# Reciprocals of the softmax denominators taken of one copy, spread over the head's partitions by DMA through DRAM

## The chip, the cores and the metric

The kernel runs on one core of one Trainium2 chip. The metric is the device time of one execution in microseconds (us), the median of three runs. A core has five engines with queues of their own: TensorE (PE, matrix products), VectorE (DVE), ScalarE (ACT), GpSimd (POOL) and SyncE (SP, which here only issues DMAs). They meet through semaphores. SBUF and PSUM are the on-chip memories, with 128 partitions each; DRAM is the memory outside.

## The reference

The kernel computes one transformer layer in fp32, cross-attention and then a feed-forward network, for 64 sequences of 128 rows by 256 columns:

```python
q = layernorm(x) @ Wq + bq;  k = ctx @ Wk + bk;  v = ctx @ Wv + bv      # 16 heads of 16 columns
energy = einsum('nqhd,nkhd->nhqk', q, k);  energy = where(mask == 0, -1e20, energy)
attn = softmax(energy / sqrt(16), axis=3)
x = x + einsum('nhqk,nkhd->nqhd', attn, v).reshape(N, L, 256) @ Wo + bo
x = x + relu(layernorm(x) @ W1 + b1) @ W2 + b2                          # 256 -> 1024 -> 256
```

The softmax is what the change touches. Its numerators, exp of the shifted scores times v, and its denominator, the sum of the exps, are made by the same matrix product; the division is done afterwards.

## The kernel before, in words

The 64 sequences go in 32 groups of two (GB = 2, T = 256 rows). Each group passes through six stages, N (layer norm of x), A (projections q, k, v), B (scores and exps), C (second half of attention, division, output product, residual), G (feed-forward) and F (its end), each one step later than the stage before. So one step holds six stages of six different groups. Six steps are written out at the start, 26 run in a loop of two steps a turn, and five are written out at the end. The order of the work on each engine is fixed by the code of `run_step` for that engine; `alone` is a wait for a semaphore that in the loop compares with a register and counts itself.

TensorE splits each fp32 operand into a high and a low part and makes three passes (L626), so a product with 256 rows of output columns in two halves is 12 matmuls. It keeps three PSUM banks A, B and C for these products in turn.

The division. `v_ones` holds each value column beside a column of ones. The product of `attend` (L673) therefore leaves, for a head in 32 partitions of `attn_ps`, the 16 numerators in the even partitions and sixteen equal copies of the denominator in the odd ones. ScalarE copies this to `attn_raw` (L399). SP sends the even partitions to `numer` and the odd ones to `denom` (L268), both of 128 partitions by 512 columns. VectorE takes the reciprocal of `denom` in two instructions of 128x256 (`reciprocals`, L543), one before and one after the output of the keys (`keys_out`, L536). GpSimd multiplies (L329), splits the result into `attn_hi` (L332) and `attn_lo` (L335), and TensorE waits for both (semaphore `attn_split`) before the output product `o` (matmuls `bank_B<-wo_...`). Behind these three GpSimd does the small power `n_rstd` (L339), for which VectorE's `xn` (L498) waits, and the split of ctx (L343, L346).

SP's queue in a step: loads of the next group (L242 to L246), `x_res` (L262), numer and denom (L268), the store (L271), the mask rows (L283), two DMAs of q (L288) and two of k (L291). VectorE's queue after the second maximum (L505): `hid_lo` 0 to 2 (L515), `xn`, `hid_lo` 3, the values (L550), the residual sum (L605). TensorE's queue ends a step with: half 0 of the second feed-forward product, `o`, the shifted scores of sequence 1, and half 1 of the second product, for which `hid_lo` 3 must be done; the next step begins with the plain scores, which wait for ScalarE's exps (L392).

## Time and profile before

| | before |
|---|---|
| runs, median (lowest to highest) | 889.76 us (889.59 to 892.43) |
| profiled execution, its own time | 889.35 us |
| its span in the trace | 887.5 us |
| TensorE busy | 828.3 us, 93% |
| VectorE busy | 636.3 us, 72% |
| ScalarE busy | 428.9 us, 48% |
| GpSimd busy | 300.8 us, 34% |
| mean granted clock of TensorE | 0.988 of full speed |

The span runs from the first to the last instruction in the trace; the execution's own time is 1.85 us longer. An engine's busy time counts instructions that compute, not waits and not DMA issues. That an engine is busy does not make it the bound: what counts is who waits for it. Instants below are microseconds from the start of the span.

### The profile page before, as it was taken

How to read it: one execution, taken by the hardware profiler on the slowest of the kernel's cores; microseconds unless marked ns; L12 is line 12 of the kernel's file. 1: busy time of each engine (PE TensorE's matmuls, PEld its weight loads, DVE VectorE, ACT ScalarE, POOL GpSimd, SP SyncE). 2: the span in 40 equal slices, each digit the busy share in tenths (PEclk: the TensorE clock that was granted, in tenths of full speed). 3: DMA queues.
4: the chain of work that ended last, by engine and by line, in shares of the span. 5: the costliest groups of instructions: out<-in, count | busy, mean ns of one | idle time of the engine just before them, and what ended most of it. 6: DMA issues, size and time to landing. Idle time of an engine off the chain costs nothing.

```text
span 887.5 us, 29519 instructions
## 1 busy us (share of the span) xinstructions
PE 828.3 (93%) x11072; PEld 775.7 (87%) x11072; DVE 636.3 (72%) x1096; ACT 428.9 (48%) x775; POOL 300.8 (34%) x300
## 2 busy tenths in 40 slices
PE   4768999999999999999999999999999999999987
PEld 3657999999999999999999999999999999999886
DVE  5667777777777777777777877767687776776673
ACT  3235444555544455554455554445555444554542
POOL 5133323433332442333344233234333324432230
PEclk9699999999999999999999999999999999999999
DMA  7323322233332223332222333222233322222110
GB/s 245 98 79 93 103 75 80 83 87 90 102 99 64 78 77 102 90 102 80 78 81 78 90 102 102 72 78 84 84 90 102 101 64 79 74 72 62 49 49 24
DMA packets 66686, 76.41 MB, mean 86 GB/s; under 512 B 6608, under 2 KB 53584, under 8 KB 66400
## 3 DMA queue, kind: packets, MB, share of 16 engines
q1 hardware_dynamic: 65376, 75.46, 28.8%
q10 hardware_dynamic: 1280, 0.53, 0.2%
q8 instruction: 22, 0.36, 0.1%
q14 instruction: 8, 0.07, 0.0%
HBM read 32.91 MB, written 8.39 MB: 47 GB/s over the span
## 4 chain that ended last, share of the span: by engine, by line
PE 84%; issue 6%; ACT 5%; DMA 2%; DVE 2%; SPq 1%; POOL 1%; ACTq 0%; POOLq 0%; DVEq 0%
PE bank_B L626 21%; PE bank_A L626 20%; PE scores L639 17%; PE bank_C L626 15%; PE attn_ps L673 7%; ACT probs L392 4%; PE bank_C L683 2%; PE bank_A L683 1%; DMA w_raw<-in_wv 1%; DVE minus_max L505 1%; PE attn_ps L657 1%; DMA q_strips<-max_rows 1%; DMA k_strips<-k_sb 0%; DVE xnT_lo L510 0%; ACTq L218 0%
## 5 line engine op out<-in xcount | busy, mean ns | idle before, releaser
L505 DVE TENSOR_REDUCE minus_max<-scores 128x8 f32<-128x1024 f32 x128 | 150.7, 1219 | 109.6 <-PE scores L639 109.5
L392 ACT ACTIVATE probs<-scores 128x1024 f32<-128x1024 f32 x128 | 124.2, 1022 | 160.0 <-PE scores L639 160.0
L626 PE MATMUL bank_A<-w_hi,hid_lo 128*128 128x256 f32 x512 | 150.4, 294 | 1.1 <-DVE hid_lo L515 1.1
L626 PE MATMUL bank_A<-w_lo,hid_hi 128*128 128x256 f32 x512 | 144.6, 282 | 0.0
L626 PE MATMUL bank_A<-w_hi,hid_hi 128*128 128x256 f32 x512 | 144.5, 282 | 0.0
L329 POOL TENSOR_TENSOR numer<-numer,denom 128x512 f32<-128x512 f32 x32 | 41.2, 1287 | 303.6 <-DVE denom L543 303.6
L515 DVE TENSOR_TENSOR hid_lo<-hid,hid_hi 128x512 fp32r<-128x512 f32 x128 | 102.8, 824 | 47.4 <-ACT hid_hi L414 47.3
L543 DVE RECIPROCAL denom<-denom 128x256 f32<-128x256 f32 x64 | 111.1, 1738 | 2.5 <-DMA denom<-attn_raw 2.4
L639 PE MATMUL scores<-k_strips,q_strips 31*128 31x128 f32 x2048 | 77.2, 288 | 30.5 <-ACT probs L392 26.9
L626 PEld LDWEIGHTS bank_A<-w_hi,hid_lo 128*128 128x128 f32 x512 | 97.6, 191 | 5.5 <-DVE hid_lo L515 1.1
L639 PEld LDWEIGHTS scores<-k_strips,q_strips 31*128 31x128 f32 x2048 | 65.3, 191 | 40.9 <-issue 22.1
L626 PEld LDWEIGHTS bank_A<-w_lo,hid_hi 128*128 128x128 f32 x512 | 97.7, 191 | 0.0
L626 PEld LDWEIGHTS bank_A<-w_hi,hid_hi 128*128 128x128 f32 x512 | 97.6, 191 | 0.0
L414 ACT ACTIVATE hid_hi<-hid 128x512 fp32r<-128x512 f32 x128 | 80.8, 631 | 22.9 <-ACT hid L407 22.1
L399 ACT ACTIVATE attn_raw<-attn_ps 128x512 f32<-128x512 f32 x64 | 38.3, 598 | 88.6 <-PE attn_ps L673 86.2
L626 PE MATMUL bank_B<-x2T_hi,w_lo 128*128 128x256 f32 x256 | 75.7, 296 | 3.0 <-DVE x2T_lo L510 3.0
L639 PE MATMUL scores<-q_strips,k_strips 32*128 32x128 f32 x2048 | 75.1, 283 | 1.7 <-DMA q_strips<-max_rows 1.7
L626 PE MATMUL bank_B<-x2T_lo,w_hi 128*128 128x256 f32 x256 | 72.4, 283 | 0.0
L626 PE MATMUL bank_B<-x2T_hi,w_hi 128*128 128x256 f32 x256 | 72.3, 282 | 0.0
L639 PEld LDWEIGHTS scores<-q_strips,k_strips 32*128 32x128 f32 x2048 | 63.0, 186 | 10.6 <-DMA q_strips<-max_rows 2.3
L673 PE MATMUL attn_ps<-probs,v_ones 128*32 128x128 f32 x2048 | 70.9, 280 | 0.4 <-ACT probs L392 0.4
L673 PEld LDWEIGHTS attn_ps<-probs,v_ones 128*32 128x32 f32 x2048 | 53.1, 111 | 8.6 <-ACT probs L392 0.6
(98 smaller groups left out, 2108.9 us busy)
## 6 DMA issues: line engine op xcount, KB each, us to landing
x_in<-in_x SPq DMA_DIRECT2D x32, 256.0 KB, 2.6
ctx_in<-in_ctx_t SPq DMA_DIRECT2D x32, 256.0 KB, 2.9
q_strips<-q_sb SPq DMA_DIRECT2D x64, 128.0 KB, 2.5
k_strips<-k_sb SPq DMA_DIRECT2D x64, 128.0 KB
x_res<-in_x SPq DMA_DIRECT2D x32, 256.0 KB, 2.6
numer<-attn_raw SPq DMA_DIRECT2D x32, 256.0 KB, 2.4
denom<-attn_raw SPq DMA_DIRECT2D x32, 256.0 KB, 2.5
out<-x_bias SPq DMA_DIRECT2D x32, 256.0 KB, 2.2
```

The lines of the kernel that those rows point to most:

```text
L329: nc.gpsimd.tensor_tensor(numer[:, :, :], numer[:, :, :], denom[:, :, :], ALU.mult).then_inc(attn_norm, 1)
L392: nc.scalar.activation(probs[:, half * 8:half * 8 + 8, :], scores[half][:, :, :], ACT.Exp, scale=SCORE_SCALE).then_inc(probs_done, 1)
L399: nc.scalar.activation(attn_raw[:, :, j * S:(j + 1) * S], attn_ps[:, :, :], ACT.Copy).then_inc(attn_out, 1)
L414: nc.scalar.activation(hid_hi[:, 2 * i:2 * i + 2, :], hid[i % 3][:, :, :], ACT.Copy).then_inc(hid_hi_done, 1)
L505: nc.vector.tensor_reduce(minus_max[:, half * 8:half * 8 + 8], scores[half][:, :, :], axis=AX.X, op=ALU.max, negate=True).then_inc(max_don ...
L515: nc.vector.tensor_tensor(hid_lo[:, 2 * i:2 * i + 2, :], hid[i % 3][:, :, :], hid_hi[:, 2 * i:2 * i + 2, :].bitcast(fp32), ALU.subtract).t ...
L543: nc.vector.reciprocal(denom[:, tile, :], denom[:, tile, :]).then_inc(recip_done, 1)
L626: ins = nc.tensor.matmul(out_ap, lhs(a, k), rhs(b, k), start=first and n == 0, stop=last and n == len(runs) - 1)
L639: ins = nc.tensor.matmul(scores[h // 8][:, h % 8, :], a, b, start=True, stop=True)
L657: nc.tensor.transpose(max_ps, minus_max[:, :], ident[:, :]).then_inc(maxT_mm, 1)
L673: ins = nc.tensor.matmul(attn_ps[32 * r:32 * r + 32, quad, :], v_ones[par][:, j, h, :, :].rearrange("p d a -> p (d a)"), probs[:, h, :], s ...
L683: ins = nc.tensor.transpose(BANK_OF[name][:, t, j * S:(j + 1) * S], src[:, j, t * P:(t + 1) * P], ident[:, :])
```

## The change

`denom` becomes a tile of 32 partitions by 128 columns. It gets one copy of each denominator: SP sends only partitions 1, 33, 65 and 97 of `attn_raw` (4 x 1024 numbers, 16 KB), and ahead of `numer` instead of behind it. VectorE takes one reciprocal of 32x128 at the place of the first of the two old ones; in the last two steps of stage C it stands ahead of `x2T_lo` where the old ones stood behind it. At the end of SP's step, behind the keys' DMAs and ahead of the next step's loads, SP waits for the reciprocal, writes it to a DRAM tensor `inverse_flat`, waits for that to land, waits for GpSimd's previous product, and issues two DMAs that read each row of the DRAM tensor for 16 partitions (2 KB each) into the new tile `inverse` (128 partitions by 512). GpSimd waits for these two instead of for the reciprocals.

```diff
--- before.py
+++ after.py
@@ -124,7 +124,9 @@
         minus_max, max_rows = sb("minus_max", [P, HEADS]), sb("max_rows", [HEADS, S])
         probs = sb("probs", [P, HEADS, S])
         attn_raw = sb("attn_raw", [P, QUADS, T])
-        numer, denom = sb("numer", [P, KT, T]), sb("denom", [P, KT, T])
+        numer, inverse = sb("numer", [P, KT, T]), sb("inverse", [P, KT, T])
+        denom = sb("denom", [HEADS * GB, S])
+        inverse_flat = nc.dram_tensor("inverse_flat", [4, QUADS, T], fp32).ap()
 
         attn_hi, attn_lo = sb("attn_hi", [P, KT, T], f32r), sb("attn_lo", [P, KT, T], f32r)
         x_res, x2 = sb("x_res", [P, GB, E]), sb("x2", [P, GB, E])
@@ -168,7 +170,7 @@
         max_rows_in, shifted_mm, probs_done, attn_mm, attn_out = sem("max_rows_in"), sem("shifted_mm"), sem("probs_done"), sem("attn_mm"), sem("attn_out")
         packed = sem("packed")
 
-        recip_done, attn_norm, attn_split, o_mm = sem("recip_done"), sem("attn_norm"), sem("attn_split"), sem("o_mm")
+        flat_in, inverse_in, recip_done, attn_norm, attn_split, o_mm = sem("flat_in"), sem("inverse_in"), sem("recip_done"), sem("attn_norm"), sem("attn_split"), sem("o_mm")
         res_bias, x2_done, x2_bias_done = sem("res_bias"), sem("x2_done"), sem("x2_bias_done")
         c_bn, c_ag, c_var_done, c_pow = sem("c_bn"), sem("c_ag"), sem("c_var_done"), sem("c_pow")
         x2n_done, x2T_mm, x2T_hi_done, x2T_lo_done = sem("x2n_done"), sem("x2T_mm"), sem("x2T_hi_done"), sem("x2T_lo_done")
@@ -264,8 +266,8 @@
 
                     alone(sp, sp_passed, attn_out, st.count("C", GB, GB))
                     alone(sp, sp_passed, attn_split, st.count("C", 2, 0))
-                    for half, dst in ((0, numer), (1, denom)):
-                        sp.dma_start(dst[:, :, :], attn_raw[half::2, :, :]).then_inc(packed, 16)
+                    sp.dma_start(denom[:, :], attn_raw[1::32, :, :]).then_inc(packed, 16)
+                    sp.dma_start(numer[:, :, :], attn_raw[0::2, :, :]).then_inc(packed, 16)
                 if st.has("F"):
                     alone(sp, sp_passed, y_done, st.count("F", 1, 1))
                     sp.dma_start(out_g[st.group("F")], x2_bias[st.parity("F")][:, :, :]).then_inc(out_stored[st.parity("F")], 16)
@@ -290,6 +292,15 @@
                     for b in range(2):
                         sp.dma_start(k_strips[par][0::2, b::2, :], k_sb[b * 64:b * 64 + 64, :, :]).then_inc(k_strips_in[par], 16)
 
+                if st.has("C"):
+                    alone(sp, sp_passed, recip_done, st.count("C", 1, 1))
+                    sp.dma_start(inverse_flat, denom[:, :]).then_inc(flat_in, 16)
+                    alone(sp, sp_passed, flat_in, st.count("C", 16, 16))
+                    alone(sp, sp_passed, attn_norm, st.count("C", 1, 0))
+                    for half in range(2):
+                        sp.dma_start(inverse[half::2, :, :], inverse_flat.rearrange("r (h k) t -> r h (k t)", h=2)[:, half, :]
+                                     .unsqueeze(1).to_broadcast((4, D, KT * T))).then_inc(inverse_in, 16)
+
             over_steps(sp, run_step)
             for stored in out_stored:
                 sp.wait_ge(stored, 16 * GROUPS // 2)
@@ -325,8 +336,8 @@
                     nc.gpsimd.tensor_tensor(x_res[:, :, :], x_res[:, :, :], bo_row[:, :, :].to_broadcast((P, GB, E)),
                                             ALU.add).then_inc(res_bias, 1)
                 if st.has("C"):
-                    alone(pool, pool_passed, recip_done, st.count("C", 2, 2))
-                    nc.gpsimd.tensor_tensor(numer[:, :, :], numer[:, :, :], denom[:, :, :], ALU.mult).then_inc(attn_norm, 1)
+                    alone(pool, pool_passed, inverse_in, st.count("C", 32, 32))
+                    nc.gpsimd.tensor_tensor(numer[:, :, :], numer[:, :, :], inverse[:, :, :], ALU.mult).then_inc(attn_norm, 1)
                     alone(pool, pool_passed, attn_norm, st.count("C", 1, 1))
                     alone(pool, pool_passed, o_mm, st.count("C", 1, 0))
                     nc.gpsimd.tensor_scalar(attn_hi[:, :, :], numer[:, :, :], 1.0, 1.0, ALU.mult,
@@ -538,9 +549,9 @@
                                                              op0=ALU.add, op1=ALU.mult)
                     ins.then_inc(k_out, 1)
 
-                def reciprocals(tile):
+                def reciprocals():
                     alone(dve, dve_passed, packed, st.count("C", 32, 32))
-                    nc.vector.reciprocal(denom[:, tile, :], denom[:, tile, :]).then_inc(recip_done, 1)
+                    nc.vector.reciprocal(denom[:, :], denom[:, :]).then_inc(recip_done, 1)
 
                 def values_out():
                     if st.k <= LAG["A"] + 1:
@@ -566,8 +577,8 @@
                     nc.vector.tensor_tensor(y[:, :, :], BANK_OF["f"][:, :, :], y[:, :, :], ALU.add).then_inc(y_done, 1)
                 if st.has("A"):
                     mask_out()
-                if st.has("C") and st.has("A"):
-                    reciprocals(0)
+                if st.has("C"):
+                    reciprocals()
                 if st.has("G"):
                     transposed_lo("G", "x2T", x2T_hi, x2T_lo, x2T_hi_done, x2T_lo_done)
                 if st.k == LAG["A"]:
@@ -577,10 +588,6 @@
                     weights_lo("w1", "w2")
                 if st.has("A"):
                     keys_out()
-                if st.has("C"):
-                    if not st.has("A"):
-                        reciprocals(0)
-                    reciprocals(1)
                 if st.has("N"):
                     par = st.parity("N")
                     alone(dve, dve_passed, x_loaded[par], st.count_alternate("N", 16, 16))
```

The order of SP's queue in the first step of the loop, from the keys' DMAs (`k_strips<-k_sb`) to the next step's loads. Before:

```order
L291 DMA k_strips<-k_sb 64x2x256 [waits k_out]
L291 DMA k_strips<-k_sb 64x2x256
L187 REGISTER_ALU
L242 ISA [waits xn_done,ctx_lo_done,keep_done,mask_row_done]
L242 DMA x_in<-in_x 128x2x256
L245 DMA ctx_in<-in_ctx_t 128x512
L246 ISA
L246 DMA mask_in<-in_mask 128x256
```

After the change:

```order
L293 DMA k_strips<-k_sb 64x2x256 [waits k_out]
L293 DMA k_strips<-k_sb 64x2x256
L189 REGISTER_ALU
L297 DMA inverse_flat<-denom 32x128 [waits recip_done]
L189 ISA
L301 DMA inverse<-inverse_flat 64x1x512 [waits flat_in,attn_norm]
L301 DMA inverse<-inverse_flat 64x1x512
L189 REGISTER_ALU
L244 ISA [waits xn_done,ctx_lo_done,keep_done,mask_row_done]
L244 DMA x_in<-in_x 128x2x256
L247 DMA ctx_in<-in_ctx_t 128x512
L248 ISA
L248 DMA mask_in<-in_mask 128x256
```

Three DMAs and three waits (`recip_done`, `flat_in`, `attn_norm`) have come between the keys and the loads of x, ctx and mask.

VectorE in the same step, from the first reciprocal to the next group's statistics (`n_stats`). Before:

```order
L526 TENSOR_SCALAR mask_row<-mask_in 4x256 [waits k_strips_in0]
L187 ISA
L543 RECIPROCAL denom<-denom 128x256 [waits packed]
L510 TENSOR_TENSOR x2T_lo<-bank_A,x2T_hi 128x512 [waits x2T_hi_done]
L536 SCALAR_TENSOR_TENSOR k_sb<-bank_C,bk_col,keep 128x256 [waits k_mm,keep_done]
L536 SCALAR_TENSOR_TENSOR k_sb<-bank_C,bk_col,keep 128x256
L543 RECIPROCAL denom<-denom 128x256 [waits packed]
L187 REGISTER_ALU
```

After the change:

```order
L537 TENSOR_SCALAR mask_row<-mask_in 4x256 [waits k_strips_in0]
L189 ISA
L554 RECIPROCAL denom<-denom 32x128 [waits packed]
L521 TENSOR_TENSOR x2T_lo<-bank_A,x2T_hi 128x512 [waits x2T_hi_done]
L547 SCALAR_TENSOR_TENSOR k_sb<-bank_C,bk_col,keep 128x256 [waits k_mm,keep_done]
L547 SCALAR_TENSOR_TENSOR k_sb<-bank_C,bk_col,keep 128x256
L189 REGISTER_ALU
```

One reciprocal of 32x128 stands where the first of 128x256 stood, and the second is gone, so `k_sb` is followed by the statistics at once.

## Rows read from the trace of the kernel before

**Rows 1.** Page, busy times: busy us, share of the span, instructions.
```profile
PE 828.3 (93%) x11072; PEld 775.7 (87%) x11072; DVE 636.3 (72%) x1096; ACT 428.9 (48%) x775; POOL 300.8 (34%) x300
```
**Rows 2.** Page, chain that ended last, by engine, share of the span.
```profile
PE 84%; issue 6%; ACT 5%; DMA 2%; DVE 2%; SPq 1%; POOL 1%; ACTq 0%; POOLq 0%; DVEq 0%
```
**Rows 3.** Waits of PE, 120 to 812 us: total us, times, longest.
```profile
PE scores L639 <- ACT probs L392: 17.4, 27, 0.7
PE scores L639 <- DMA q_strips<-max_rows: 0.2, 1, 0.2
```
**Rows 4.** Timeline of PE, one loop step: start, us, instruction [idle before <-releaser].
```profile
480.46 0.28 PE L626 MATMUL bank_B<-wo_hi,attn_lo 128*128 128x256 f32 x1
...
483.07 0.38 PE L626 MATMUL bank_A<-w_hi,hid_lo 128*128 128x256 f32 x1
...
485.36 0.84 PE L639 MATMUL scores<-k_strips,q_strips 31*128 31x128 f32 x20 [0.60 <-ACT probs L392]
```
**Rows 5.** Timeline of SP's queue, same step.
```profile
469.72 1.24 SPq L291 DMA_DIRECT2D k_strips<-k_sb  x2
471.88 0.39 SPq L242 DMA_DIRECT2D x_in<-in_x  x1
```
**Rows 6.** Timeline of DVE, same step.
```profile
466.23 1.74 DVE L543 RECIPROCAL denom<-denom 128x256 f32<-128x256 f32 x1
...
469.55 1.74 DVE L543 RECIPROCAL denom<-denom 128x256 f32<-128x256 f32 x1
...
476.15 1.28 DVE L515 TENSOR_TENSOR hid_lo<-hid,hid_hi 128x512 fp32r<-128x512 f32 x2
478.16 0.69 DVE L515 TENSOR_TENSOR hid_lo<-hid,hid_hi 128x512 fp32r<-128x512 f32 x1 [0.73 <-ACT hid_hi L414]
478.77 0.73 DVE L498 TENSOR_SCALAR xn<-x_in,n_mv,n_rstd 128x256 f32<-128x256 f32 x2
480.12 0.69 DVE L515 TENSOR_TENSOR hid_lo<-hid,hid_hi 128x512 fp32r<-128x512 f32 x1 [0.62 <-ACT hid_hi L414]
```
**Rows 7.** Page, DMA issues: KB each, median us from issue to landing.
```profile
denom<-attn_raw SPq DMA_DIRECT2D x32, 256.0 KB, 2.5
out<-x_bias SPq DMA_DIRECT2D x32, 256.0 KB, 2.2
mask_in<-in_mask SPq DMA_DIRECT2D x32, 128.0 KB, 3.3
```
**Rows 8.** Chain that ended last, 816 to 888 us: start, us, what.
```profile
830.24 1.78 DMA q_strips<-max_rows
```
**Rows 9.** Timeline of POOL, the loop step of rows 4.
```profile
471.47 1.28 POOL L329 TENSOR_TENSOR numer<-numer,denom 128x512 f32<-128x512 f32 x1 [9.39 <-DVE denom L543]
473.05 0.62 POOL L332 TENSOR_SCALAR attn_hi<-numer 128x512 fp32r<-128x512 f32 x1 [0.29 <-POOL numer L329]
473.85 1.28 POOL L335 TENSOR_TENSOR attn_lo<-numer,attn_hi 128x512 fp32r<-128x512 f32 x1 [0.18 <-POOL attn_hi L332]
475.09 0.70 POOL L339 TENSOR_TENSOR n_rstd<-n_var,minus_half 128x2 f32<-128x2 f32 x1
```
**Rows 10.** Timeline of DVE and POOL, the last step of stage C.
```profile
857.93 5.12 DVE L515 TENSOR_TENSOR hid_lo<-hid,hid_hi 128x512 fp32r<-128x512 f32 x4
...
857.89 1.30 POOL L329 TENSOR_TENSOR numer<-numer,denom 128x512 f32<-128x512 f32 x1 [8.14 <-DVE denom L543]
859.28 0.94 POOL L332 TENSOR_SCALAR attn_hi<-numer 128x512 fp32r<-128x512 f32 x1
860.30 1.60 POOL L335 TENSOR_TENSOR attn_lo<-numer,attn_hi 128x512 fp32r<-128x512 f32 x1
```
**Rows 11.** Timelines of SP's queue and PE, first step of stage C.
```profile
57.23 1.24 SPq L291 DMA_DIRECT2D k_strips<-k_sb  x2
...
64.28 0.28 PE L626 MATMUL bank_B<-wo_hi,attn_lo 128*128 128x256 f32 x1
```
**Rows 12.** Timelines of SP's queue and PE, last step of stage C.
```profile
849.95 0.61 SPq L268 DMA_DIRECT2D denom<-attn_raw  x1
...
862.42 0.28 PE L626 MATMUL bank_B<-wo_hi,attn_lo 128*128 128x256 f32 x1
```

## The prediction

> **What bounds the kernel now.** I read the busy times first: TensorE is busy for 828.3 of 887.5 us, VectorE for 72% [rows 1]. Then the chain that ended last: 84% of it is TensorE, 2% VectorE, 1% GpSimd [rows 2]. Then TensorE's waits in the steady part: in 692 us it waited 17.4 us for ScalarE's exps and 0.2 us for one DMA, and there is no row with VectorE or GpSimd as releaser [rows 3]. So for the 26 steps of the loop VectorE's work is hidden, and the time is TensorE's own work plus one small wait a step. A relief of VectorE is worth nothing there. What the reader should look for instead is a branch with little room: the division must be done when TensorE reaches the product `o`. That is at 480.46 [rows 4], and `attn_lo` ends at 473.85 + 1.28 = 475.13 [rows 9]. The room before the change is 5.3 us.
>
> **What the change removes.** In each of 32 steps, two reciprocals of 1.74 us [rows 6]. One of 32x128 stays. It has half the columns, so I take half of one old one, 0.87 us (bounds: 0.87, and 1.74 if the time did not fall with the columns). VectorE gains 3.48 - 0.87 = 2.6 us a step, 83 us of busy time. On the path it is worth 0 in the loop, for the reason above. The reciprocal starts at 466.2 and is done at about 467.1, before SP has issued the keys, so its length decides nothing there. Denom's small DMA ahead of numer's also costs nothing: both must land, and the later of the two is again of 256 KB.
>
> **What it adds: a chain of two DMAs, one after the other.** Walk it in the loop step of rows 4 to 9.
>
> 1. SP issues the two DMAs of the keys from 469.72 for 1.24 us, to 470.96 [rows 5]. The reciprocal has been done long before. The next issue before the change came 0.92 us later, behind four waits (471.88, rows 5), so I take 0.15 us for one wait, and 471.1 for the write to DRAM.
> 2. Its landing. The nearest rows: 1.78 us for the 8 KB DMA of the maxima [rows 8], 2.2 us for a store of 256 KB to DRAM, 2.5 us for 256 KB between SBUF tiles [rows 7]. It is small, but queued right behind the keys. I take 2.0 (bounds 1.78 and 2.5): landed at 473.1.
> 3. Two waits (0.3), then two issues of 0.6 us each as for denom; the second starts at 473.1 + 0.3 + 0.6 = 474.0.
> 4. Its landing: 128 KB, of which 16 partitions read one row. Bounds 1.78 [rows 8] and 3.3, the mask's DMA, which also reads one row of DRAM for many partitions but has two others ahead of it [rows 7]. I take 2.4, near the 2.5 of the plain copies: 476.4, and GpSimd starts at 476.5 instead of 471.47.
> 5. GpSimd's three instructions took 475.13 - 471.47 = 3.65 us [rows 9], hence 480.15 without contention.
> 6. Contention. Moved by 5 us, they now run beside VectorE's `hid_lo` (476.15 and 478.16, rows 6) instead of beside the maxima. Rows 10 show that meeting: four `hid_lo` took 5.12 us where one alone takes 0.69 [rows 6], `attn_hi` 0.94 for 0.62 and `attn_lo` 1.60 for 1.28. GpSimd lost 0.02 + 0.32 + 0.32 = 0.66 us. In the loop VectorE has pauses, so I take 0.4 (bounds 0 and 0.66).
>
> The sum is 480.55, against 480.46 when TensorE wants it. So the chain ends where the room ends: 0.1 us late. With all lower bounds it ends at 471.1 + 1.78 + 0.3 + 0.6 + 1.78 + 0.1 + 3.65 = 479.3, 1.1 us early, and costs 0. With all upper bounds, 471.1 + 2.5 + 0.9 + 3.3 + 0.1 + 3.65 + 0.66 = 482.2, 1.75 us late. A delay here is paid in full and every step, because the shifted scores, the exps and the next step's plain scores all stand behind `o` in TensorE's queue.
>
> For the write to DRAM the trace shows no small transfer; its stores of 256 KB land in 2.2 us, its copies of 256 KB into SBUF in 2.5 [rows 7], so I do not price DRAM as the slower target. The Trainium skill does ("DMA: Bandwidth & Descriptors", the section on the anatomy of one DMA): most of a transfer's fixed time is the receipt of the write, and the page calls DRAM the heaviest target for it. By that the write would stand at the upper bound of step 2, 2.5 us, and the chain 0.6 us late instead of 0.1, which is the first rival below; the stores of 2.2 us disagree.
>
> **What stands behind the moved instructions.** On GpSimd, `n_rstd` goes from 475.09 to about 480.55 and ends at 481.25. VectorE's `xn` waits for it (now 478.77, rows 6), and `hid_lo` 3 behind it: 481.3 + 0.73 + 0.69 = 482.7 alone, 483.3 with a `hid_lo` of 1.28 us as in rows 10. TensorE wants it at 483.07 + 0.1 [rows 4] and then has 0.60 us of slack, as it waits for the exps at 485.36 anyway [rows 4]. So up to 483.8 it is free: 0. Behind it the values, the residual sum and its statistics slide by 2 us into VectorE's pause; the 2.6 us that VectorE gained cover them. On SP, the loads of the next group are issued 3.5 us later, a whole step ahead of their use: 0. With the loop's waits on `hid_lo` and `n_rstd` covered, the loop costs 26 x 0.1 = 2.6 us.
>
> **The ends.** In the first step of stage C there is less work on TensorE and less room. The keys are issued at 57.23, `o` starts at 64.28: 7.05 us [rows 11], where the loop has 10.74. The chain needs 1.24 + 0.15 + 2.0 + 0.3 + 0.6 + 2.4 + 0.1 + 3.65 = 10.4 us less some 1.1: the keys leave up to 0.3 earlier, as no reciprocal stands before them, and waits written out without registers are shorter (I take 0.8 in all for SP's and GpSimd's). So 9.35 - 7.05 = 2.3 us late (bounds 1.3 and 3.5, by the landings). The second and third steps have the loop's room and the short waits: 0. In the last step of stage C there are no keys: denom lands at about 852.5 (849.95 + 2.5, rows 12), reciprocal to 853.4, write landed 855.5, second read issued 856.2, landed 858.6, GpSimd starts 858.7 instead of 857.89 [rows 10]. `attn_lo` would end at 862.7 instead of 861.9, and `o` starts at 862.42 now [rows 12]: 0.4 us late, bounds 0 and 1.5. 3.35 us of reciprocals went from this path and come back as DMAs; with the lower bounds of both the new one is as long as the old. Together 2.7 us.
>
> **Sum.** 2.6 + 2.7 = 5.3 us on the profiled execution's 889.35, 894.7. That execution was 0.41 us under the median of the runs, so I say 895.1 us.
>
> **Rivals.**
> - *The division is clearly late in every step.* One of the two landings is nearer its upper bound (the write queued behind 256 KB of keys, the sixteenfold read as slow as the mask's), and `attn_lo` comes 0.3 to 1 us late. For it: six links in a row, none with slack. Against it: bounds on the other side as well. At 0.6 us: 26 x 0.6 + 2.7 = 18.3, 908 us.
> - *Nothing is late in the loop.* The DMAs land in 1.8 to 2.2 us and only the ends cost: 889.8 + 2 = 892, or less if the first step's delay is partly taken up in the fill. For it: 0.1 us of lateness is far inside the bounds.
> - *Faster.* The place is the two ends, where steps are short and VectorE's queue is part of the path: it is freed of 2.6 us in each of some five steps there. If the landings are at their lower bounds, the loop costs nothing, the first step 1.3 us and the last 0, and some of the freed time is gained on `x2T_lo`, the keys or `hid_lo`: at 0.8 us a step, 889.8 + 1.3 - 4 = 887 us. Against it: the chain of the end is ScalarE's and TensorE's work as much as VectorE's, and it decides only if every link of the chain is short.
> - *Contention alone.* By the Trainium skill ("GPSIMD Engine Reference", key points) GpSimd shares its SBUF interfaces with VectorE's instructions that read two SBUF inputs, which `hid_lo` does; the trace agrees with 5.12 us for four [rows 10]. As a mechanism here it would hold `hid_lo` 3 until after 483.8: 26 x 0.4 + 2.7 = 13 us, 903.
>
> **Chances.** The forecast (late by 0.03 to 0.3 us a step, 893 to 901): 0.42. Late by more: 0.21 by the DMAs, 0.05 by contention alone. Nothing late in the loop: 0.27. Faster: 0.05. A measurement of this kernel can tell about 0.3%, 2.7 us, from no change, so 892.4 is the bound: the third case counts as the same, those before it as slower. Slower 0.68, same 0.27, faster 0.05. The range is 890.5 to 909: below it the faster case and a corner of the third, above it the upper part of the first rival, where both landings are near their ends.
>
> **What would show it.** In the changed trace: one reciprocal a step of 32x128 at 0.9 us; the write to DRAM landing in 2.0 and the reads in 2.4 us; GpSimd's product 6.8 us after the first issue of the keys; and a new row among TensorE's waits, `bank_B` at L626 released by GpSimd's `attn_lo`, of a tenth of a microsecond a step and over 2 us in the first step of stage C. VectorE should be down by 83 us without effect. The prediction is wrong if that row is missing in the loop, if it is over 0.5 us a step, or if TensorE waits for `hid_lo` instead. If `hid_lo` shows no longer durations, the contention term was not there.

## The result: 992.65 us, 11.6% slower

| | before | after |
|---|---|---|
| median of 4 runs each, us | 889.67 (887.25 to 892.43) | 992.65 (988.15 to 997.56) |
| ratio, 95% interval | | 1.116 (1.109 to 1.123) |
| span of the profiled execution, us | 887.5 | 987.4 |
| mean granted TensorE clock | 0.988 | 0.953 |

The forecast was 895.1 us with a range of 890.5 to 909. The direction was right. The size was not: the kernel lost 103 us, and I expected 5.3.

The page of the kernel after: busy times, the chain by engine, and one row of its DMA issues (KB each, median us to landing; 2.6 us before).

```profile
PE 866.3 (88%) x11072; PEld 804.0 (81%) x11072; DVE 572.9 (58%) x1064; ACT 429.5 (43%) x775; POOL 299.1 (30%) x300
...
PE 33%; DMA 20%; issue 16%; POOL 11%; DVE 8%; SPq 6%; ACT 5%; POOLq 1%; DVEq 0%; ACTq 0%
...
x_in<-in_x SPq DMA_DIRECT2D x32, 256.0 KB, 4.1
```

VectorE lost 63 us of busy time against [rows 1], which is the relief that the change was to give. TensorE is busy for 38 us more with the same 11,072 instructions, so they run slower. In the chain, TensorE's share fell from 84% [rows 2] to 33%, and DMA and GpSimd stand for 31%, where they had 3%.

TensorE's waits of the kernel after, 120 to 812 us (total us, times, longest), to be held against [rows 3]:

```profile
PE bank_B L633 <- POOL attn_lo L346: 50.5, 24, 2.9
PE bank_A L633 <- DVE hid_lo L526: 6.4, 11, 0.6
PE scores L646 <- ACT probs L403: 5.4, 12, 0.7
```

The row that the prediction asked for is there, with 2.1 us a step instead of 0.1. So are two of its signs of being wrong: the row is over 0.5 us a step, and TensorE waits for `hid_lo`. The wait for the exps shrank from 17.4 to 5.4 us. It stands behind half 1 of the second product, and that product now waits for `hid_lo` or runs at a lower clock itself, while the exps go on beside it.

**One loop step, link by link.** The chain of the kernel after (start, us, what) from the keys to `o`:

```profile
497.64 0.59 SPq L293
...
499.09 1.83 DMA inverse_flat<-denom
...
501.08 0.58 SPq L301
501.70 5.13 DMA inverse<-inverse_flat
...
507.01 1.30 POOL numer L340
...
509.46 1.27 POOL attn_lo L346
...
510.85 1.93 PE bank_B L633 x12
```

GpSimd's product starts 9.37 us after the keys' issue, where 6.8 were predicted. Up to there every link but one agrees within 0.2 us: the write landed in 1.83 us (2.0 taken), but the second read in 5.13 (2.4 taken, upper bound 3.3). That one link is 2.73 us too long. GpSimd's three instructions take 3.72 us, nearly the 3.65 they took before: the 0.4 us of contention of step 6 is missing here, because the late start has moved them behind `hid_lo` 2.

**Where 99.9 us of span went.** The keys' first DMA of step 6, the first of the loop, and that of step 31, its last, frame 25 steps. SP's queue before and after:

```profile
130.25 1.24 SPq L291 DMA_DIRECT2D k_strips<-k_sb  x2
...
782.84 1.24 SPq L291 DMA_DIRECT2D k_strips<-k_sb  x2
```

```profile
143.67 1.24 SPq L293 DMA_DIRECT2D k_strips<-k_sb  x2
...
873.80 1.24 SPq L293 DMA_DIRECT2D k_strips<-k_sb  x2
```

Before, a step takes 652.59 / 25 = 26.10 us, after 730.13 / 25 = 29.21. So 77.5 us were lost in these 25 steps, 13.4 ahead of them and 8.9 behind.

The 3.1 us a step are found between two places of TensorE's queue. In the kernel before, `o` follows the matmul ahead of it at once. In the kernel after, TensorE stands still there. Rows of TensorE, of the kernel before and of the kernel after, each in one loop step:

```profile
481.96 1.17 PE L639 MATMUL scores<-q_strips,k_strips 32*128 32x128 f32 x32
```

```profile
510.85 0.38 PE L633 MATMUL bank_B<-wo_hi,attn_lo 128*128 128x256 f32 x1 [2.38 <-POOL attn_lo L346]
...
512.71 2.09 PE L646 MATMUL scores<-q_strips,k_strips 32*128 32x128 f32 x32
...
517.12 1.17 PE L646 MATMUL scores<-k_strips,q_strips 31*128 31x128 f32 x32 [0.35 <-ACT probs L403]
```

From the shifted scores (`scores<-q_strips,k_strips`) to the next plain scores (`scores<-k_strips,q_strips`) it is 3.40 us before (481.96 to 485.36, [rows 4]) and 4.41 after. The averages over the steps from 200 to 800 us, by the starts of TensorE's instructions: `o` starts 2.40 us behind the matmul ahead of it, where it was 0.12; from `o` to the shifted scores it is 1.87 us instead of 1.50, where a late `o` at full clock has 1.61 (experiment 2); from there to the plain scores 3.91 instead of 3.45. So of 3.1 us, 2.4 are the wait at `o` with its restart, and 0.7 are slower instructions behind it. The second part is the clock. Windows of the kernel after (stretch; busy us and count of PE, PEld, DVE, ACT, POOL; granted clock; DMA share; GB/s), at the wait ahead of `o` and behind it:

```profile
509.00:510.80 1.80, 0.00 (x0) 0.00 (x0) 0.00 (x0) 0.00 (x0) 1.62 (x3) 1.00 0.00 0
...
511.80:512.80 1.00, 1.00 (x11) 0.77 (x9) 1.00 (x3) 0.00 (x0) 0.82 (x2) 0.65 0.00 0
512.80:513.80 1.00, 1.00 (x20) 1.00 (x24) 1.00 (x1) 0.00 (x0) 0.78 (x1) 0.50 0.00 0
```

TensorE stood for 2.38 us, and about a microsecond after it resumed its clock fell to 0.50, the 1.2 GHz level, for the shifted scores: 2.09 us against 1.17 at full clock. It does not fall in every step, so the average is smaller than in this one. The prediction had no term for this.

### The profile page after: what moved, and what is told of

The parts are those of the page before. It is cut to its first block, busy times and chain, and to the rows that moved or that the text cites. A ratio compares the mean times of both kernels' runs of the same rounds, so it can differ in the third digit from the quotient of the medians.

```text
span 987.4 us, 29666 instructions
## 1 busy us (share of the span) xinstructions
PE 866.3 (88%) x11072; PEld 804.0 (81%) x11072; DVE 572.9 (58%) x1064; ACT 429.5 (43%) x775; POOL 299.1 (30%) x300
## 2 busy tenths in 40 slices
DMA packets 69119, 77.47 MB, mean 78 GB/s; under 512 B 6992, under 2 KB 56016, under 8 KB 68832
## 4 chain that ended last, share of the span: by engine, by line
PE 33%; DMA 20%; issue 16%; POOL 11%; DVE 8%; SPq 6%; ACT 5%; POOLq 1%; DVEq 0%; ACTq 0%
DMA inverse<-inverse_flat 13%; PE bank_A L633 11%; PE bank_B L633 8%; PE scores L646 7%; DMA inverse_flat<-denom 5%; POOL numer L340 4%; SPq L293 3%; PE attn_ps L680 3%; DVE hid_lo L526 3%; POOL attn_lo L346 2%; POOL attn_hi L343 2%; ACT probs L403 2%; PE bank_C L690 2%; SPq L301 2%; DVE k_sb L547 2%
## 5 line engine op out<-in xcount | busy, mean ns | idle before, releaser
L340 POOL TENSOR_TENSOR numer<-numer,inverse 128x512 f32<-128x512 f32 x32 | 43.7, 1365 | 501.7 <-DMA inverse<-inverse_flat 501.7
L633 PE MATMUL bank_A<-w_hi,hid_lo 128*128 128x256 f32 x512 | 152.6, 298 | 10.0 <-DVE hid_lo L526 10.0
L526 DVE TENSOR_TENSOR hid_lo<-hid,hid_hi 128x512 fp32r<-128x512 f32 x128 | 115.6, 923 | 35.2 <-ACT hid_hi L425 35.1
L509 DVE TENSOR_SCALAR xn<-x_in,n_mv,n_rstd 128x256 f32<-128x256 f32 x64 | 31.9, 537 | 137.1 <-POOL n_rstd L350 137.1
L633 PE MATMUL bank_B<-wo_hi,attn_lo 128*128 128x256 f32 x128 | 42.1, 329 | 64.3 <-POOL attn_lo L346 59.3
L646 PE MATMUL scores<-q_strips,k_strips 32*128 32x128 f32 x2048 | 88.2, 317 | 1.7 <-DMA q_strips<-max_rows 1.7
L646 PEld LDWEIGHTS scores<-q_strips,k_strips 32*128 32x128 f32 x2048 | 74.7, 217 | 11.8 <-issue 3.5
L633 PEld LDWEIGHTS bank_B<-wo_hi,attn_lo 128*128 128x128 f32 x128 | 26.6, 208 | 70.3 <-issue 37.0
```

Source lines behind the costliest of these rows:

```text
L340: nc.gpsimd.tensor_tensor(numer[:, :, :], numer[:, :, :], inverse[:, :, :], ALU.mult).then_inc(attn_norm, 1)
L509: nc.vector.tensor_scalar(dst[:, j, :], src[:, j, :], mv[:, j, 0:1], rstd[:, j:j + 1], ALU.subtract, ALU.mult).then_inc(done, 1)
L526: nc.vector.tensor_tensor(hid_lo[:, 2 * i:2 * i + 2, :], hid[i % 3][:, :, :], hid_hi[:, 2 * i:2 * i + 2, :].bitcast(fp32), ALU.subtract).t ...
L633: ins = nc.tensor.matmul(out_ap, lhs(a, k), rhs(b, k), start=first and n == 0, stop=last and n == len(runs) - 1)
L646: ins = nc.tensor.matmul(scores[h // 8][:, h % 8, :], a, b, start=True, stop=True)
```

## The experiments

Ratios are to the kernel before on the same chip. "A step" is the distance between the two keys' DMAs above, divided by 25; before it is 26.10 us.

### 1. Is the relief worth anything by itself?

```diff
-                def reciprocals(tile):
+                def reciprocals():
                     alone(dve, dve_passed, packed, st.count("C", 32, 32))
-                    nc.vector.reciprocal(denom[:, tile, :], denom[:, tile, :]).then_inc(recip_done, 1)
+                    nc.vector.reciprocal(one_copy[:, :], denom[0:HEADS * GB, 0, 0:S]).then_inc(recip_done, 1)
```

> The kernel before with one reciprocal of 32x128 a step in place of the two of 128x256; GpSimd multiplies by denominators that were never inverted, so the division is left out. VectorE is relieved of 83 us, no DMA is added. My theory: VectorE's time is hidden, so 889.7 us, within 1.5 us. Rival (the ends, where steps are short, gain from it): 885 to 888 us.

Measured: 889.70 us, ratio 0.9997 (0.998 to 1.001), 26.10 us a step. VectorE's busy time fell to 554.3 us and nothing moved. So the whole loss belongs to the write, the two reads and what they push back. (The small denom DMA ahead of numer is also new and was not run alone; in the 64-row kernel of experiment 2 the reciprocal starts 3.57 us ahead of the keys' issue, where it started 3.49 us ahead before.)

### 2. Why do the reads take 5 us?

The reads' source is `inverse_flat`, 4 rows, each read by 16 partitions. Three causes were open: the 16-fold read of a row, the read of what has just been written, and the pattern's shape, whose outermost dimension is 4. Both kernels here read rows of `x` in place of the reciprocals, in two DMAs of 128 KB as before, and no row twice.

```diff
# rows_4x16: outermost dimension 4, 16 different rows inside
+    sp.dma_start(inverse[half::2, :, :], rows[0:4, half:32:2, :]).then_inc(inverse_in, 16)
# rows_64, rows_64_timed: outermost dimension 64
+    sp.dma_start(inverse[half::2, :, :], rows[:, half, :]).then_inc(inverse_in, 16)
```

> The changed kernel, but the two reads fetch 64 different rows of 2 KB of x instead of the inverses (the output is then not the reference's). The source's outermost dimension is still 4. Theory A (a DMA with an outermost dimension of 4 runs on 4 of the 16 DMA engines): as slow as in the changed kernel, second issue to GpSimd's product 4.5 to 5.3 us, time 985 to 995 us. Theory B (sixteen reads of one DRAM row are slow) and theory C (reading what was just written is slow): 2.4 to 2.8 us, time 893 to 905 us.

> As rows_4x16, with the same bytes and descriptors, but the source's outermost dimension is 64. Theory A: second issue to product falls to 2.4 to 2.8 us and the time to 893 to 905 us, with over 0.25 of the DMA engines busy while the reads run. Theories B and C expect no difference between this and rows_4x16.

Measured: 998.6 us (one run) and 915.7 us (one run). The reads' landing in the chain that ended last, rows_4x16 and then rows_64, one loop step each:

```profile
504.99 5.39 DMA inverse<-in_x
```

```profile
517.23 2.56 DMA inverse<-in_x
```

Neither the repeated row nor the fresh write is the cause: without both, the reads are as slow as in the kernel after. Between the two kernels here the outermost dimension and the place of the rows in DRAM change, and the time halves; experiment 3 takes the place out again. What 4 outermost does is seen in the last step of stage C, where nothing else is on the DMA engines. Windows of the kernel after, 2.0 us behind the reads' first issue, and of the timed run of the 64-row kernel, 1.5 us behind it:

```profile
954.10:954.60 0.50, 0.50 (x4) 0.50 (x4) 0.00 (x0) 0.08 (x1) 0.00 (x0) 0.50 0.25 98
...
955.60:956.10 0.50, 0.50 (x5) 0.50 (x5) 0.04 (x1) 0.42 (x1) 0.00 (x0) 0.78 0.24 94
```

```profile
878.20:878.70 0.50, 0.50 (x5) 0.50 (x4) 0.00 (x0) 0.00 (x0) 0.00 (x0) 0.50 0.54 184
878.70:879.20 0.50, 0.50 (x4) 0.50 (x4) 0.00 (x0) 0.09 (x1) 0.00 (x0) 0.50 0.67 164
```

From 954.1 us on the share is 0.24 to 0.27 for 2 us, what 4 engines of 16 give, with 94 to 106 GB/s. In the half microsecond ahead of these rows it is 0.37 and 131 GB/s, so the share alone would not settle it. With 64 rows outermost the share goes up to 0.67 and the rate up to 184 GB/s. The DMA packets in the stretch of the reads say more, of the kernel after and then of the 64-row kernel:

```profile
DMA packets 137, 0.28 MB, mean 65 GB/s; under 512 B 8, under 2 KB 8, under 8 KB 136
```

```profile
DMA packets 161, 0.28 MB, mean 75 GB/s; under 512 B 32, under 2 KB 32, under 8 KB 160
```

Both have the 128 packets of 2 KB that are the data, and one larger packet of another queue. Beside them stand 8 short ones with 4 outermost and 32 with 64, so 4 and 16 for each of the two DMAs. Over the whole run rows_4x16 has 69,119 packets, as the kernel after has, and rows_64 has 69,887: 12 more for each of its 64 reads. The Trainium skill has this as a rule ("DMA: Bandwidth & Descriptors", the section "Why a DMA increments its semaphore by 16 and not by 1"): a DMA runs on the largest number of engines, up to 16, that divides the slowest dimension (sizes of 1 left out) of both its patterns. For 4 and 64 that is 4, for 64 and 64 it is 16, and both counts and the share of 0.25 agree.

The 64-row kernel was timed as well:

> The same kernel as rows_64 (different rows of x, outermost dimension 64, output not the reference's), now timed against the kernel before. It has the landing of about 2.5 us that my prediction assumed. Theory: 913 to 918 us, 20 us over the 895 predicted, of which the loop takes about 12 (xn and the last hid_lo behind GpSimd's moved work) and the first three steps about 8. Rival (the single run was a slow one): 893 to 903 us.

Measured: 914.03 us, ratio 1.027 (1.025 to 1.030), 26.62 us a step. So the four engines cost 992.65 - 914.0 = 79 us of the 103, with what hangs on them. The other 24 us are there even with reads that land in 2.7 us: 13 in the 25 steps and 11.5 outside them. Its waits, 120 to 812 us, and TensorE's rows at the end of one division:

```profile
PE bank_A L633 <- DVE hid_lo L526: 14.7, 26, 0.6
PE bank_B L633 <- POOL attn_lo L346: 4.6, 14, 1.3
```

```profile
522.84 0.38 PE L633 MATMUL bank_B<-wo_hi,attn_lo 128*128 128x256 f32 x1 [0.22 <-POOL attn_lo L346]
...
524.45 1.17 PE L646 MATMUL scores<-q_strips,k_strips 32*128 32x128 f32 x32
526.16 0.39 PE L633 MATMUL bank_A<-w_hi,hid_lo 128*128 128x256 f32 x1 [0.53 <-DVE hid_lo L526]
...
527.95 1.17 PE L646 MATMUL scores<-k_strips,q_strips 31*128 31x128 f32 x32
```

The longest row of waits, `hid_lo`, misleads. The place that the prediction costed at zero does show it: `n_rstd` stands behind the division, `xn` behind `n_rstd`, `hid_lo` 3 behind `xn`, and TensorE waits up to 0.6 us for it. But from the shifted to the plain scores this step takes 3.50 us, and on average 3.45, as before. The wait for `hid_lo` stands where the wait for the exps stood, and costs nothing. What the loop lost is at `o`: from 200 to 800 us the gap ahead of it is 0.46 us on average instead of 0.12, and from `o` to the shifted scores it is 1.61 us instead of 1.50. Together that is 0.45 us a step. GpSimd's three instructions take 4.2 us on average here, against 3.7 before, so the contention of step 6 is there.

### 3. The same data over 16 engines

One read per batch row, with the 16-fold repetition outermost:

```diff
-    for half in range(2):
-        sp.dma_start(inverse[half::2, :, :], ... .unsqueeze(1).to_broadcast((4, D, KT * T))).then_inc(inverse_in, 16)
+    for r in range(4):
+        sp.dma_start(inverse[32 * r:32 * r + 32, :, :], inverse_flat[r].rearrange("(h k) t -> h (k t)", h=2)
+                     .unsqueeze(0).to_broadcast((D, 2, KT * T))).then_inc(inverse_in, 16)
```

> The changed kernel with the inverses read by four DMAs (one for each 32 partitions, outermost dimension 16) instead of two, from the same DRAM tensor. Theory A: the last is issued 1.8 us after the first and lands 2.0 us later, the product starts 2.1 us earlier, TensorE waits 0.3 us a step instead of 2.1, no clock loss: 895 to 912 us. Theory B: every read still hits one row sixteen times, no faster than the changed kernel: 985 us or more. Theory C: likewise.

Measured: 933.77 us, ratio 1.050 (1.047 to 1.053), 27.30 us a step: a miss, over the 912 of the theory and far below the 985 of its rivals. This computes what the kernel after computes, 59 us faster. SP's queue shows why it doesn't reach 914, and TensorE's waits (120 to 812 us) what it costs:

```profile
525.49 2.50 SPq L301 DMA_DIRECT2D inverse<-inverse_flat  x4
```

```profile
PE bank_B L633 <- POOL attn_lo L346: 22.6, 26, 2.1
PE bank_A L633 <- DVE hid_lo L526: 14.4, 25, 0.6
```

The last read lands in 2.25 us, though it reads one DRAM row for sixteen partitions and the row has just been written. So neither that nor the rows' place in DRAM makes a read slow. But the issues take SP 2.50 us instead of the 1.18 of the two reads, and they stand on the chain.

Then VectorE's order was changed in this kernel: `hidden_lo(3)` was put ahead of the normalisation of x, so that it no longer waits for `n_rstd`.

> spread16 with the last hid_lo ahead of xn in VectorE's queue, so that it no longer waits for GpSimd's n_rstd. Theory (in spread16 TensorE waits 14.4 us for this hid_lo, held by xn and slowed by GpSimd): that wait goes, 933.8 falls to 915 to 922 us. Rival (the shifted exps behind the late output product hide it): 930 us or more.

Measured: 938.77 us, ratio 1.055 (1.053 to 1.057), so 5 us slower. TensorE's waits, 200 to 800 us, first of `spread16`, then of this kernel:

```profile
PE bank_B L633 <- POOL attn_lo L346: 17.5, 22, 1.0
PE bank_A L633 <- DVE hid_lo L526: 12.6, 22, 0.6
```

```profile
PE bank_B L632 <- POOL attn_lo L346: 21.0, 22, 1.5
PE scores L645 <- ACT probs L403: 14.4, 22, 0.7
```

The wait for `hid_lo` is gone and the one for the exps is back in its place. Beside it, `hid_lo` now meets the division: `attn_lo` takes 1412 ns on average, before 1272, and `n_rstd` 1027, before 701. So the `hid_lo` wait is not 0.6 us a step to be had: it only stands where the exps' wait stood, as in the 64-row kernel.

### 4. How much is the clock?

Twenty matmuls without use, from tiles already loaded, fill TensorE's wait ahead of `o`.

```diff
+    bank_free(pe, st, "o")
+    for n in range(20):
+        nc.tensor.matmul(BANK_OF["o"][:, n % 2, :], w["wv"][0][:, 0, 0:P], w["wo"][0][:, 0, :], start=True, stop=True)
     pe.wait_ge(attn_split, st.count("C", 2, 2))
```

> The changed kernel with 20 more matmuls a step on TensorE, into the bank that the output product overwrites, issued where it waits for GpSimd; they fill 2.3 us of idle time and compute nothing that is used. Theory (about 1.4 us a step is lost because TensorE idles and is then granted the lower clock for the output product and the scores): the time falls to 950 to 970 us, the granted clock stays at 1.00 in the stretch behind the wait. Rival (the clock does not matter there, only the wait): 990 us or more.

Measured: 975.29 us, ratio 1.095 (1.093 to 1.097), 28.68 us a step. The window of 200 to 800 us, first of the kernel after, then of this one:

```profile
200.00:800.00 600.00, 545.52 (x7109) 508.63 (x7107) 358.35 (x675) 273.71 (x499) 184.61 (x183) 0.97 0.28 79
```

```profile
200.00:800.00 600.00, 586.22 (x7661) 552.48 (x7654) 367.01 (x692) 276.73 (x504) 191.50 (x189) 1.00 0.28 80
```

The clock stays at 1.00, so the wait did cause the fall. The kernel gets 17 us faster, less than the 23 to 43 expected. Behind `o` all of the 0.7 us a step has come back: from the shifted to the plain scores it is 3.45 us again, where the kernel after had 3.91. But the twenty matmuls, with what is left of the wait, hold TensorE at `o` for about 0.16 us a step more than the wait alone did. In several steps `attn_lo` is ready before they are done; in the last step of stage C it ends at 948.47 and `o` starts at 950.16. So the clock is worth 0.7 us a step, and the 0.53 by which the step got shorter understate it.

### 5. Do the next loads share the four engines?

SP waits for the reads to land before it issues the loads of x, ctx and mask.

```diff
+    if st.has("A"):
+        alone(sp, sp_passed, inverse_in, st.count("C", 32, 32))
```

> The changed kernel, but SP issues the next group's loads only once the inverses have landed. In the changed kernel the reads took 4.5 to 5.3 us in the loop and 4.1 us at the end, where no loads follow. Theory (the loads of 640 KB behind them share the same four DMA engines and lengthen the reads by about 0.7 us): product 0.7 us earlier, 992.7 falls to 970 to 982 us. Rival (the reads alone take that long on four engines): 990 us or more.

Measured: 974.46 us, ratio 1.095 (1.092 to 1.098), 28.75 us a step. In the loop the reads land in 4.0 to 4.6 us instead of 4.4 to 5.4, and the load of x behind them in 2.8 instead of 4.1. So about half a microsecond of the 5.1 is the loads queued behind them, and over 4 us remain on four engines that serve nothing else.

### 6. The chain started earlier

The write goes ahead of the wait for the queries, and the reads ahead of the wait for the keys. `early` keeps the two slow reads; `early_spread16` has the four of experiment 3.

```diff
+    if st.has("C"):
+        write_inverse()
     alone(sp, sp_passed, q_out, st.count("A", 1, 1))
...
+    if st.has("C"):
+        read_inverse()
     alone(sp, sp_passed, k_out, st.count("A", 1, 1))
```

> The changed kernel with SP's queue in another order: the write to DRAM is issued ahead of the queries' DMAs and the two reads (still with an outermost dimension of 4) ahead of the keys', instead of both behind the keys. Theory (what costs is the length of the chain from the keys on, the slow reads are harmless if begun early): the reads are issued about 2 us before the keys would be and land in 5 us, GpSimd is done 1.5 us before TensorE wants it, the loop goes back to 26.1 us a step and only the first steps cost: 890 to 898 us. Rival (the reads hold four DMA engines and so the keys or the next loads, whose lateness is the cost): still over 930 us.

> As early, with four reads of outermost dimension 16 in place of the two of 4. Theory: 888 to 895 us, the loop at 26.1 us a step, and less at the two ends than early. Rival as for early: no difference between the two would mean that the reads' length no longer matters once they are begun early.

Measured: 897.81 us, ratio 1.009 (1.007 to 1.011), and 895.28 us, ratio 1.006 (1.005 to 1.008); 26.12 and 26.08 us a step. `early` is in its range, `early_spread16` just above its 888 to 895. The reads in `early` are still slow, which SP's and GpSimd's rows of one loop step show together: issued from 500.07, product at 505.95.

```profile
500.07 1.15 SPq L282 DMA_DIRECT2D inverse<-inverse_flat  x2
501.34 1.31 SPq L311 DMA_DIRECT2D k_strips<-k_sb  x2
```

```profile
505.95 1.29 POOL L349 TENSOR_TENSOR numer<-numer,inverse 128x512 f32<-128x512 f32 x1 [12.44 <-DMA inverse<-inverse_flat]
```

Same bytes and same four engines, but GpSimd's product starts 4.6 us behind the keys' issue instead of 9.4, and the loop costs nothing. So the chain cost 78 us in the loop, 65 of them by the slow reads, only because it hung on the keys, with 5.3 us of room. `hid_lo` is as slow here as in the 64-row kernel, and free. Its group between 200 and 800 us in `early`, and TensorE's waits there:

```profile
L535 DVE TENSOR_TENSOR hid_lo<-hid,hid_hi 128x512 fp32r<-128x512 f32 x93 | 125.5, 1377 | 2.4 <-ACT hid_hi L434 2.2
```

```profile
PE scores L655 <- ACT probs L412: 9.2, 19, 0.7
PE bank_A L642 <- DVE hid_lo L535: 4.4, 11, 0.7
```

What is left of `early_spread16`, 5.6 us of span, is lost ahead of the loop: its keys of step 6 are issued at 136.49 instead of 130.25, so 6.2 us late. The keys of stage C's first step come at 59.56 instead of 57.23, as the reads are now issued ahead of them, and the granted clock from 60 to 80 us is 0.74 instead of 1.00. That window in `early_spread16`, then in the kernel before:

```profile
60.00:80.00 20.00, 15.69 (x190) 13.87 (x186) 12.24 (x21) 5.54 (x10) 8.85 (x9) 0.74 0.29 80
```

```profile
60.00:80.00 20.00, 15.19 (x247) 13.51 (x240) 14.72 (x26) 7.49 (x13) 7.80 (x9) 1.00 0.31 92
```

I tried to win this back by leaving the reads behind the keys in the steps up to 5.

> early_spread16, but in the written-out first steps the reads stand behind the keys' DMAs (the write stays early). Theory (in early_spread16 the first three steps lose 6 us because the queries and keys are issued 2.3 us later): 890 to 893 us. Rival (they lose because the division is late there in either order): 895 us or more.

Measured: 897.54 us, ratio 1.009 (1.007 to 1.011). The loop is at 26.08 us, and the keys of step 6 come at 139.62, later still. The time is the rival's (895 or more), and the cost of the first steps did not come back; that the late division is what costs them was not shown apart.

### 7. The DMAs issued by GpSimd

The write and the reads leave SP's queue; GpSimd issues the write and the four reads ahead of its own product.

```diff
+    alone(pool, pool_passed, recip_done, st.count("C", 1, 1))
+    nc.gpsimd.dma_start(inverse_flat, denom[:, :]).then_inc(flat_in, 16)
...
+    for r in range(4):
+        nc.gpsimd.dma_start(inverse[32 * r:32 * r + 32, :, :], ...).then_inc(inverse_in, 16)
```

> The write and four reads of outermost dimension 16 issued from GpSimd's own queue, right behind the reciprocal, where GpSimd waits anyway; SP's queue is that of the kernel before but for the small denom DMA. Theory: nothing on SP is late, the reads land before 476 of the old loop step, the loop is 26.1 us a step and the first steps lose less than in early_spread16 (which lost 6 us there): 888 to 893 us. Rival (descriptors made on GpSimd take so long, or collide with VectorE, that the product is late): over 900 us.

Measured: 900.48 us, ratio 1.011 (1.009 to 1.014), 26.22 us a step: a miss, at the bound of the rival (900). It is near `early`, not at the level of the kernel before. The reads land in 2.9 us, and TensorE waits 11.3 us for `hid_lo` between 200 and 800 us. The loop loses 0.1 us a step, so here too these waits cost little, and most of the loss lies in the first and last steps. How much of it is the issues' own work on GpSimd was not separated.

No variant beat the kernel before: the relief that the DMAs buy is worth 0 (experiment 1), so the best that can come out is no loss.

## Why the prediction missed

- **What bounds the kernel: right.** TensorE, with VectorE's work hidden. VectorE fell by 63 us where 83 were forecast. With the reciprocal alone it fell by 82, and no time came of it (ratio 0.9997). The other 18.6 us came back as longer instructions: against that kernel `hid_lo` is 14.9 us longer and `xn` 8.4, `n_var` 3.4 shorter. The groups of VectorE in the kernel after (count | busy us, mean ns):

```profile
L526 DVE TENSOR_TENSOR hid_lo<-hid,hid_hi 128x512 fp32r<-128x512 f32 x128 | 115.6, 923 | 35.2 <-ACT hid_hi L425 35.1
...
L509 DVE TENSOR_SCALAR xn<-x_in,n_mv,n_rstd 128x256 f32<-128x256 f32 x64 | 31.9, 537 | 137.1 <-POOL n_rstd L350 137.1
```

  The same groups take 100.7 us (806 ns) and 23.5 us (408 ns) with the reciprocal alone.
- **Step 2, the write's landing: right.** 1.83 us for 2.0. The Trainium skill's remark on DRAM as the heaviest target ("DMA: Bandwidth & Descriptors", anatomy of one DMA) would have made it 2.5, and that section describes DMAs issued by GpSimd, where SP issues here; the trace does not show it for this write.
- **Step 4, the reads' landing: this is the step that failed.** I took 2.4 us, with 3.3 as the upper bound, from DMAs that have their partitions outermost. It was 5.13. I compared by bytes and did not look at the outermost dimension, which is 4; the rule on it stands on the same page of the Trainium skill as the remark that the prediction weighed. The rival "clearly late" named this link, but took it only to 3.3 us, so its 908 was far off as well. A row could have warned me: on 4 engines the two reads of 128 KB put on each what 1 MB puts on each of 16, and 256 KB between tiles already took 2.5 us [rows 7].
- **Step 5: right. Step 6: its contention did not appear.** GpSimd took 3.72 us where 4.05 were forecast, as the late reads had moved its instructions past `hid_lo` 2. In the 64-row kernel, where the reads land nearly as assumed, it took 4.2 us on average, so there the term is real.
- **"A delay here is paid in full": right, and too small.** 2.4 us of lateness at `o` cost 3.1 us a step, as the clock fell behind it. The prediction did not weigh the clock at all. It is worth 0.7 us a step (experiment 4).
- **What stands behind the moved instructions, costed at 0: right in the loop, with a wrong size inside.** I allowed `hid_lo` 3 up to 1.28 us; it took 1.75, and TensorE does wait for it, up to 0.6 us. That fits into the 0.60 us of slack at the exps, and costs nothing. The 1.28 was read from the last step, and the 0.69 from one loop step [rows 6]. The next step of the kernel before has another figure, as VectorE's and GpSimd's rows show:

```profile
506.26 1.82 DVE L515 TENSOR_TENSOR hid_lo<-hid,hid_hi 128x512 fp32r<-128x512 f32 x1 [0.71 <-ACT hid_hi L414]
```

```profile
480.19 1.77 POOL L346 TENSOR_TENSOR ctx_lo<-ctx_in,ctx_hi 128x512 fp32r<-128x512 f32 x1 [0.18 <-POOL ctx_hi L343]
...
506.24 1.29 POOL L346 TENSOR_TENSOR ctx_lo<-ctx_in,ctx_hi 128x512 fp32r<-128x512 f32 x1 [0.18 <-POOL ctx_hi L343]
```

  The two meet in both steps. Where `hid_lo` starts 0.07 us first (480.12), it takes 0.69 us and `ctx_lo` 1.77; where `ctx_lo` starts 0.02 us first, it takes 1.29 and `hid_lo` 1.82. The two kinds of step take turns from 240 to 800 us. In the kernel after, `ctx_lo` starts first in every step from 200 to 800 us.
- **The lateness with quick reads: 0.45 us a step for 0.1.** The 64-row kernel is the prediction's own case, and it measured 914, not 895. Its loop lost 13 us, where the forecast had 2.6 and the first rival 15.6.
- **The ends, 2.7 us: wrong.** 22.3 us were lost outside the 25 steps, 13.4 of them ahead of the keys of step 6. In stage C's first step the reads took 5.23 us, and the step grew from 21.08 to 30.65 us. Even with 64 rows outermost some 11.5 us are lost outside the loop (8.1 ahead, 3.4 behind). I had priced one late wait in one step; there the first step of stage C grows by 6.1 us and not by 2.3. What its links are was not followed.

So of 103 us: 79 are the four engines with their wait, slow clock and ends; 24 are the rest, for which I forecast 5.3.

**What stays open.** What exactly costs the fill 6 us in `early_spread16` once the loop costs nothing, and what costs it 8 us in the 64-row kernel. That `hid_lo` and `ctx_lo` slow each other is read from which of them starts first; no run took one of them away. And no kernel reads the written rows in two DMAs with a large outermost dimension: that this would give the 914 us of the 64-row kernel is argued from experiments 2 and 3.

## What to carry to other kernels

Price a DMA by the number of engines that its outermost dimension lets it use, not by its bytes alone: the same 128 KB took 5.1 us with 4 outermost and 2.7 with 64. Before a round trip through DRAM is put on an engine's relief, look at what its chain hangs on; with the same slow reads it cost 78 us in the loop behind the keys, and nothing when GpSimd's product came 4.8 us earlier. A wait can cost TensorE more than its length: behind 2.4 us of idling its clock was at half. And a row of waits is not yet a cost: 14.7 us of waits for `hid_lo` cost nothing, as another wait of the same length went away.

## What the runs showed of the hardware

- Two reads of 64 partitions with 4 outermost kept to 4 of 16 DMA engines: share 0.25, 98 GB/s, 4 short packets for each DMA instead of 16; 4.0 to 4.6 us with the next loads held back, 4.4 to 5.4 with them behind. A load behind them suffers too: x lands in 4.1 us after the change, in 2.6 before.
- A 16-fold read of one DRAM row costs nothing extra, and neither does reading what has just been written: 5.39 us without both and 5.13 with at 4 outermost, and 2.25 with both at 16.
- 2.38 us of idle TensorE brought its granted clock from 1.00 to 0.50 about 1 us after it resumed, and the 32 shifted scores took 2.09 us instead of 1.17. Filled with matmuls, the clock stayed at 1.00.
- VectorE's `hid_lo` and GpSimd's `ctx_lo`, both of 128x512, starting within 0.1 us: the first keeps its time (0.69 or 1.29 us), the second takes 1.77 to 1.82 us.
